# Folding the projection's bias into the weights of a graph-attention kernel

## The chip, the cores and the metric

The kernel runs on one core of one Trainium2 chip. The metric is the device time of one execution in microseconds (us), given as the median of several runs, with the lowest and the highest beside it. Engines are called by their short names: PE (TensorE), DVE (VectorE), ACT (ScalarE), POOL (GpSimd) and SP (SyncE, which only issues transfers here).

## The reference

The input x has 10,000 rows of 512 numbers; `src` and `dst` list 10,000 edges, sorted by `dst`. The block is a graph attention followed by a small feed-forward part:

```
xn    = layernorm(x)                          # (x - mean) * rstd, per row
Wx[h] = xn @ Ws[h] + Wb[h]                    # 8 heads, 512 -> 64 each
s     = leaky_relu(Wx[dst] . a1 + Wx[src] . a2 + a_b)
alpha = softmax of s over the edges that share a dst
x1    = x + segment_sum(alpha * Wx[src])      # the heads side by side, 512 columns
out   = x1 + ffn(layernorm(x1))               # 512 -> 64 -> 512, quantised weights and activations
```

The projection is computed for the source row of each edge: 80 tiles of 128 edges, each a 128x512 by 512x512 product, to which the 512 numbers of the bias are added.

## The kernel before, in words

Five instruction streams (POOL L474, ACT L602, PE L755, DVE L921, SP L372) are written out by hand and meet only at semaphores. An engine works its stream strictly in order, so a wait holds back all that stands behind it on that engine. The kernel has four stretches.

**Setup.** SP loads the first rows of x, the indices, the attention vectors and the weights `Wsb` (128 x 4 x 512: the 512 input rows in four chunks). DVE and POOL multiply the weights with the attention vectors (L982, L506) and DVE reduces them to the score weights `wts`. PE averages these over the input rows (L796, a product with a matrix of 1/512), DVE subtracts the average (L1000), splits the result in a high and a low part, `wparts` (L1003, L1004), and raises `wts_ready`, for which PE waits at L798 before stage 1 goes on. ACT rounds `Wsb` to the high part `Whi` (L640) after its first group; POOL later forms the low part `Wlo` (L545).

**Stage 1, 20 groups of four row tiles.** For each tile PE transposes the rows (L765), ACT copies the result as a high part `xThi` (`high1`, L607), DVE subtracts it to get the low part (L942) and takes statistics (L939); for each group PE multiplies both parts with `wparts` (L783) and folds the scores back (L788). In ACT's stream the order is `group1(-1)`, `Whi` (L640), `group1(0)`, `group1(1)`, then a loop. `group1(g)` holds the four `high1` copies of group g+1. At the end DVE computes mean and 1/std of all rows and writes two tables of scores (`tables`, L1035); the source table also holds the two numbers with which ACT normalises a gathered row, -mean*rstd and rstd. SP stores the tables to memory (L416).

**POOL beside stage 1.** POOL's stream after the weights product is: 64 indirect scatters, one per column of edges (L517, `EARLY` = 64); 8 indirect gathers of rows of x (L526); `Wlo` (L545); five small instructions that split the bias into three bf16 rows, `bpart` (L549 to L553); the gates (L556, L557); then it waits for the tables.

**Stage 2, 20 groups of four edge tiles.** POOL issues 12 indirect gathers per group (4 from each score table, L531 and L536, and 4 of rows of x, L526), one or two groups ahead. Per tile ACT normalises (`norm_tile`, L658), PE transposes (L821), ACT and DVE split in high and low parts (L664, L1093), and PE projects in `project` (L824): 8 products with `Whi` and `Wlo` (L831, L832), 4 with the low part (L835) and one with the three bias rows (L836). DVE weighs the result from PSUM and carries the running sum (L1153, L1156, L1163). A short repair of rows that cross partitions follows (L1224 to L1248).

**Stage 3, 40 steps of two tiles,** gathers the finished rows (L598) and computes the feed-forward part.

Of the kernel before, what the change touches and what calls it, by code (L numbers as in the profile page):

```python
# [17 lines left out]
ALU = mybir.AluOpType  # L18
ACT = mybir.ActivationFunctionType
# [3 lines left out]
BF16 = mybir.dt.bfloat16  # L23
I32 = mybir.dt.int32

P = 128
# [43 lines left out]
def build(nc, x, src, dst, Ws, Wb, a_w, a_b, w_up, w_down, out):  # L70
    N, D = x.shape
    H, _, DH = Ws.shape
    F = w_up.shape[0]
    E = src.shape[0]
    C = D // P
# [22 lines left out]
    with ExitStack() as ctx:  # L98
        def sb(name, shape, dt=F32):
            return ctx.enter_context(nc.sbuf_tensor(name, shape, dt))  # L100

        def sem(name):
            return ctx.enter_context(nc.semaphore(name))
# [7 lines left out]
        misc_ps = bank[6:8]  # L111
# [6 lines left out]
        inv_d = sb("inv_d", [P, P])  # L118
        epsT = sb("epsT", [P, 1])
        warm = sb("warm", [P, 2])  # L120
        magicN = sb("magicN", [P, 1])
        onesB = sb("onesB", [P, P], BF16)

        Wsb = sb("Wsb", [P, C, H, DH])
        awb = sb("awb", [P, H, 2 * DH])
        wbb = sb("wbb", [P, D])
        abb = sb("abb", [P, H])
        prod = sb("prod", [P, C, H, DH])
        Whi = sb("Whi", [P, C, D], F32R)
# [4 lines left out]
        s_sb = sb("s_sb", [4 * H, 2, GR * P])  # L134
        zrow = sb("zrow", [P, RW])
        const_s = sb("const_s", [P, H])
        bpart = sb("bpart", [1, 3, D], BF16)
        brest = sb("brest", [1, D])
        brow = sb("brow", [3, D], BF16)

        dst_i = sb("dst_i", [P, ET], I32)
        nxt_i = sb("nxt_i", [P, ET], I32)
# [18 lines left out]
        xTlo = sb("xTlo", [P, 2, C, GR * P], F32R)  # L161
# [6 lines left out]
        meanT = sb("meanT", [P, NT])  # L168
# [3 lines left out]
        rstdT = sb("rstdT", [P, NT])  # L172
        dst_tab = sb("dst_tab", [P, NT, H])
        src_tab = sb("src_tab", [P, NT, SW])
# [11 lines left out]
        vbuf = sb("vbuf", [P, 2, D])  # L186
# [47 lines left out]
        W_in = [sem(f"W_in{c}") for c in range(C)]  # L234
# [16 lines left out]
        prod2_ready = sem("prod2_ready")  # L251
        Whi_ready = sem("Whi_ready")
        Wlo_ready = sem("Wlo_ready")
        bparts_ready = sem("bparts_ready")
        brow_in = sem("brow_in")
        gcol_ready = sem("gcol_ready")
        gates_ready = sem("gates_ready")
        wsum_ready = sem("wsum_ready")
# [114 lines left out]
        def _(sp):  # L373
# [42 lines left out]
                sp.dma_start(tab[0:FULL * P, :].rearrange("(p j) w -> p j w", j=FULL), sbt[:, 0:FULL, :]).then_inc(done, 16)  # L416
                sp.dma_start(tab[FULL * P:N, :], sbt[P - TN:P, FULL, :]).then_inc(done, 16)

            sp.wait_ge(bparts_ready, 1)
            for k in range(3):  # L420
                sp.dma_start(brow[k:k + 1, :], bpart[:, k, :]).then_inc(brow_in, 16)

            def rows_store(G, b):
                sp.wait_ge(group_done, G + 1)
                sp.dma_start(rows_v[:, bass.ds(G * GR, GR), :], row[:, b, :, :]).then_inc(rows_out[b], 16)
# [49 lines left out]
        def _(gp):  # L475
# [65 lines left out]
            for b in range(2):  # L541
                gather_x(b, b)

            gp.wait_ge(Whi_ready, 1)
            gp.tensor_tensor(Wlo[:], Wsb[:].rearrange("p c h d -> p c (h d)"), Whi[:].bitcast(F32), ALU.subtract).then_inc(Wlo_ready, 1)  # L545

            gp.wait_ge(bias_in, 32)
            gp.sem_inc(pool_gate, 1)
            ch.link(gp.tensor_copy(bpart[:, 0, :], wbb[0:1, :]))  # L549
            ch.link(gp.tensor_tensor(brest[:], wbb[0:1, :], bpart[:, 0, :], ALU.subtract))  # L550
            ch.link(gp.tensor_copy(bpart[:, 1, :], brest[:]))
            ch.link(gp.tensor_tensor(brest[:], brest[:], bpart[:, 1, :], ALU.subtract))
            gp.tensor_copy(bpart[:, 2, :], brest[:]).then_inc(bparts_ready, 1)  # L553

            gp.wait_ge(gcol_ready, 1)
            ch.link(gp.memset(gates[:], -BIG))  # L556
# [46 lines left out]
        def _(act):  # L603
# [11 lines left out]
            def group1(g, b):  # L615

                more, last = not isinstance(g, int) or g + 1 < NG1, x_in[:, 2 * (1 - b) + 1, 1, :]

                def col(tab):
                    return tab[:, bass.ds(g + 1, 1)]  # L620

                if more:
                    for r in range(GR):
                        wait(act, s1_done, g)
                        high1(GR * (g + 1) + r, 1 - b, r)
                        if r == GR - 2:
                            act.activation(junk[:, 0, :], last, ACT.Identity, accum_out=col(xsum)).then_inc(sum1_done, 1)
                    act.wait_ge(sum1_done, g + 2)
                    act.activation(col(xneg), col(xsum), ACT.Copy, scale=-1.0 / D).then_inc(neg1_done, 1)
                if not isinstance(g, int) or g >= 0:  # L630
                    scores1(g, b)
                if more:
                    act.wait_ge(neg1_done, g + 2)
                    act.activation(junk[:, 1, :], last, ACT.Square, bias=col(xneg), accum_out=col(xsq)).then_inc(sq1_done, GR)

            group1(-1, 1)

            for c in range(C):
                act.wait_ge(W_in[c], 16)
            act.activation(Whi[:], Wsb[:].rearrange("p c h d -> p c (h d)"), ACT.Copy).then_inc(Whi_ready, 1)  # L640
            group1(0, 0)
            group1(1, 1)
            with act.Fori(1, NG1 // 2 - 1) as i:
                group1(2 * i, 0)
                group1(2 * i + 1, 1)
# [110 lines left out]
        def _(pe):  # L756
# [38 lines left out]
            for c in range(C):  # L795
                mm = pe.matmul(misc_ps[0][:, 0:2 * H], inv_d[:], wts[:, c, :], start=(c == 0), stop=(c == C - 1))  # L796
            mm.then_inc(wmean_ready, 1)
            pe.wait_ge(wts_ready, 1)  # L798
            group1(0, 0, 16)
            group1(1, 1, 32)  # L800
# [23 lines left out]
            def project(t, r):  # L824

                pe.wait_ge(hi2_done, t + 1)
                wait(pe, v_done, t - 1)
                ps = proj_ps[r % 2]
                for c in range(C):
                    hi = xThi[:, r % 2, c, 0:P]  # L830
                    pe.matmul(ps[:], hi, Whi[:, c, :], start=(c == 0), stop=False)  # L831
                    pe.matmul(ps[:], hi, Wlo[:, c, :], start=False, stop=False)  # L832
                pe.wait_ge(lo2_done, t + 1)
                for c in range(C):
                    pe.matmul(ps[:], xTlo[:, r % 2, c, 0:P], Whi[:, c, :], start=False, stop=False)  # L835
                pe.matmul(ps[:], onesB[0:3, :], brow[:], start=False, stop=True).then_inc(mm_done, 1)  # L836


            pe.wait_ge(aux_ready, 2)
# [2 lines left out]
            for c in range(C):  # L842
                mm = pe.transpose(misc_ps[1].bitcast(BF16)[0:F, c * P:(c + 1) * P], dn_t[:, c, :], identB[:])
            mm.then_inc(aux_done, 1)
            pe.wait_ge(brow_in, 48)
            pe.wait_ge(Wlo_ready, 1)
            turn2(0, 0)
            for t in range(GR):
# [73 lines left out]
        def _(ve):  # L922
            ch = Chain(ve, dve_chain)
            ve.memset(inv_d[:], 1.0 / D)
            ve.memset(onesB[:], 1.0)
            ve.memset(epsT[:], LN_EPS)
            ve.memset(magicN[:], -MAGIC)
            ve.memset(mrun[:], 0.0)
# [51 lines left out]
            for c in range(C):  # L980
                ve.wait_ge(W_in[c], 16)
                mark = ch.mark(ve.tensor_tensor(prod[:, c, :, :], Wsb[:, c, :, :], awb[:, :, 0:DH], ALU.mult))  # L982
                if c > 0:
# [16 lines left out]
            ch.link(ve.tensor_tensor(wts[:], wts[:], misc_ps[0][:, 0:2 * H].unsqueeze(1).to_broadcast([P, C, 2 * H]),  # L1000
                                     ALU.subtract))

            ch.link(ve.tensor_copy(wparts[:, :, 0:2 * H], wts[:]))  # L1003
            ve.tensor_tensor(wparts[:, :, 2 * H:4 * H], wts[:], wparts[:, :, 0:2 * H].bitcast(F32),  # L1004
                             ALU.subtract).then_inc(wts_ready, 1)

# [28 lines left out]
            def tables(lo, hi):  # L1035
                tiles = (slice(None), slice(lo, hi))
                rb = rstdT[tiles].unsqueeze(2).to_broadcast([P, hi - lo, H])
                ch.mark(ve.scalar_tensor_tensor(src_tab[:, lo:hi, H], meanT[tiles], -0.5, rstdT[tiles], ALU.mult, ALU.mult))
                ch.mark(ve.tensor_copy(src_tab[:, lo:hi, H + 1], rstdT[tiles]))
                ch.link(ve.tensor_tensor(dst_tab[tiles], raw_s[:, lo:hi, 0:H], rb, ALU.mult))  # L1040
                ch.mark(ve.tensor_tensor(dst_tab[tiles], dst_tab[tiles], const_s[:].unsqueeze(1).to_broadcast([P, hi - lo, H]), ALU.add))
                return ve.tensor_tensor(src_tab[:, lo:hi, 0:H], raw_s[:, lo:hi, H:2 * H], rb, ALU.mult)
# [297 lines left out]
```

## Time and profile before

| | us |
|---|---|
| median of 3 runs | 771.87 |
| lowest, highest | 768.05, 774.06 |
| the profiled execution, its own time | 773.41 |
| its span, first to last instruction | 771.5 |

| stretch of the profile (us) | PE busy | DVE busy | ACT busy | POOL busy |
|---|---|---|---|---|
| 34.3 to 114.5 (80.2), stage 1 | 79.83 | 76.12 | 68.85 | 61.88 |
| 129.6 to 451 (321.4), stage 2 while gathers are issued | 290.18 | 224.70 | 106.16 | 250.79 |
| 480 to 771 (291), stage 3 | 167.14 | 241.21 | 240.10 | 81.75 |

Times are counted from the start of the span. A row of a timeline gives the start, the duration, the engine, the line, the operation with its output and inputs, and in square brackets how long the engine was idle before it and what ended that. Matmuls overlap one another, so the distance between two starts says more than the duration of one. On POOL about 0.3 us marked `issue` follows each indirect transfer.

### The profile page before, as it was taken

To read this page: it belongs to the slowest core of one execution; us is meant where nothing else is said; L and a number is where in the kernel's file an instruction comes from. 1 tells how busy PE (TensorE), PEld (TensorE's weight loads), DVE (VectorE), ACT (ScalarE), POOL (GpSimd) and SP (SyncE) were. 2 spreads that over 40 slices of the span, in tenths; PEclk is the share of its full clock that TensorE was granted. 3 is DMA by queue.
4 is the path that set the end of the run, shared out by engine and by line. 5 is a ranking of instruction groups with operands and counts; after the bars stand their busy time and mean duration, and the time that the engine had idled before them with its cause. 6 is when DMAs were issued, how large, how long until landed. Compare 5 with 4: busy or idle time off the path is not lost. (4 is left out here: it accounts for less than half of the span.)

```text
span 771.5 us, 11795 instructions
## 1 busy us (share of the span) xinstructions
PE 580.3 (75%) x2838; PEld 396.0 (51%) x2838; DVE 601.1 (78%) x1748; ACT 440.3 (57%) x913; POOL 444.7 (58%) x435
## 2 busy tenths in 40 slices
PE   1999993898999999999998994056566665665665
PEld 1777762565776666666666663033333333333332
DVE  7899998485867777667776675379888898898896
ACT  3688881332333333333323331299888898898894
POOL 5777785777777777777777775533333332223300
PEclk9999996799999999999999998555555555555555
DMA  8577771036354433444433444458777787787712
GB/s 235 171 223 223 224 241 39 4 113 222 119 175 131 138 113 113 141 142 142 136 114 113 144 136 160 133 147 246 236 238 234 234 246 235 230 244 230 220 81 107
DMA packets 47596, 130.66 MB, mean 169 GB/s; under 512 B 18540, under 2 KB 18540, under 8 KB 45142
## 3 DMA queue, kind: packets, MB, share of 16 engines
q1 hardware_dynamic: 26790, 86.52, 33.4%
q0 software_dynamic: 20784, 43.91, 22.3%
q14 instruction: 16, 0.13, 0.1%
q8 instruction: 6, 0.10, 0.1%
HBM read 87.29 MB, written 43.45 MB: 169 GB/s over the span
## 5 line engine op out<-in xcount | busy, mean ns | idle before, releaser
L598 POOL DMA_INDIRECT row<-edge_rows,last_sb x80 | 80.8, 1009 | 163.8 <-DVE negm L1276 148.4
L831 PE MATMUL bank_pair<-Whi,xThi 128*128 128x512 f32 x320 | 135.8, 424 | 24.9 <-DVE vbuf L1156 24.9
L664 ACT ACTIVATE xThi<-bank_pair 128x512 fp32r<-128x512 f32 x80 | 47.7, 597 | 150.3 <-PE bank_pair L821 150.3
L832 PE MATMUL bank_pair<-Wlo,xThi 128*128 128x512 f32 x320 | 128.9, 403 | 0.0
L531 POOL DMA_INDIRECT ssrc<-src_table,gather_i x80 | 88.7, 1109 | 31.3 <-issue 22.5
L536 POOL DMA_INDIRECT sdst<-dst_table,gather_i x80 | 86.7, 1084 | 24.4 <-issue 24.4
L526 POOL DMA_INDIRECT xg<-in_x,gather_i x80 | 83.4, 1042 | 24.4 <-issue 24.4
L517 POOL DMA_INDIRECT last_edge<-scat x80 | 80.7, 1009 | 24.3 <-issue 24.3
L658 ACT ACTIVATE xn<-xg,ssrc 128x512 f32<-128x512 f32 x80 | 64.6, 808 | 45.5 <-DMA xg<-in_x,gather_i 30.8
L835 PE MATMUL bank_pair<-Whi,xTlo 128*128 128x512 f32 x320 | 87.7, 396 | 0.0
L889 PE MATMUL bank_pair<-identF,vbuf 128*128 128x128 f32 x160 | 39.3, 427 | 61.8 <-ACT vbuf L716 61.8
L831 PEld LDWEIGHTS bank_pair<-Whi,xThi 128*128 128x128 f32 x320 | 61.8, 193 | 39.9 <-ACT xThi L664 17.9
L889 PEld LDWEIGHTS bank_pair<-identF,vbuf 128*128 128x128 f32 x160 | 31.4, 224 | 79.0 <-ACT vbuf L716 45.0
L889 PE MATMUL bank_pair<-identF,carry 128*128 128x128 f32 x160 | 39.1, 426 | 40.0 <-ACT carry L716 40.0
L832 PEld LDWEIGHTS bank_pair<-Wlo,xThi 128*128 128x128 f32 x320 | 62.1, 194 | 11.4
L835 PEld LDWEIGHTS bank_pair<-Whi,xTlo 128*128 128x128 f32 x320 | 60.4, 189 | 14.6
L1093 DVE TENSOR_TENSOR xTlo<-bank_pair,xThi 128x512 fp32r<-128x512 f32 x80 | 54.6, 683 | 15.8 <-ACT xThi L664 15.7
L1104 DVE COPY score<-mrun 128x8 f32<-128x8 f32 x20 | 4.1, 204 | 75.6 <-DMA sdst<-dst_table,gather_i 75.6
L889 PEld LDWEIGHTS bank_pair<-identF,carry 128*128 128x128 f32 x160 | 31.4, 224 | 57.1 <-ACT carry L716 34.8
L1153 DVE TENSOR_TENSOR carry<-row,wc 128x512 f32<-128x512 f32 x80 | 54.8, 685 | 3.1 <-issue 1.7
L1156 DVE TENSOR_TENSOR vbuf<-bank_pair,wc 128x512 f32<-128x512 f32 x80 | 54.6, 682 | 2.1 <-PE bank_pair L836 2.1
L942 DVE TENSOR_TENSOR xTlo<-bank_pair,xThi 128x512 fp32r<-128x512 f32 x80 | 52.5, 677 | 4.7 <-ACT xThi L607 3.7
(231 smaller groups left out, 1329.9 us busy)
## 6 DMA issues: line engine op xcount, KB each, us to landing
x_in<-in_x SPq DMA_DIRECT2D x59, 512.0 KB, 5.0
edge_rows<-row SPq DMA_DIRECT2D x19, 1056.0 KB, 4.0
out<-prod SPq DMA_DIRECT2D x39, 512.0 KB, 3.7
xg<-in_x SPq DMA_DIRECT2D x19, 512.0 KB, 4.6
last_edge<-scat POOLq DMA_INDIRECT x80
xg<-in_x,gather_i POOLq DMA_INDIRECT x80, 3.7
ssrc<-src_table,gather_i POOLq DMA_INDIRECT x80, 2.6
sdst<-dst_table,gather_i POOLq DMA_INDIRECT x80
```

Of the source, the lines that this page charges most:

```text
L517: gp.indirect_dma_start(last_edge, bass.IndirectOffsetOnAxis(ap=scat[:, t, 0:1], axis=0), scat[:, t, 1:2], None, bounds_check=lim_nodes, o ...
L526: gp.indirect_dma_start(xg[:, b, r, :], None, x, bass.IndirectOffsetOnAxis(ap=gather_i[:, G, 1, r:r + 1], axis=0), bounds_check=lim_nodes, ...
L531: gp.indirect_dma_start(ssrc[:, b, r, :], None, src_table, bass.IndirectOffsetOnAxis(ap=gather_i[:, G, 1, r:r + 1], axis=0), bounds_check= ...
L536: gp.indirect_dma_start(sdst[:, b, r, :], None, dst_table, bass.IndirectOffsetOnAxis(ap=gather_i[:, G, 0, r:r + 1], axis=0), bounds_check= ...
L598: gp.indirect_dma_start(rg_pair(a)[:, k, :], None, rows, bass.IndirectOffsetOnAxis(ap=last_sb[:, 2 * q + k:2 * q + k + 1], axis=0), bounds ...
L658: act.activation(xn[:, r % 2, :], xg[:, b, r, :], ACT.Identity, bias=ssrc[:, b, r, H:H + 1], scale=ssrc[:, b, r, H + 1:H + 2]).then_inc(no ...
L831: pe.matmul(ps[:], hi, Whi[:, c, :], start=(c == 0), stop=False)
L832: pe.matmul(ps[:], hi, Wlo[:, c, :], start=False, stop=False)
L835: pe.matmul(ps[:], xTlo[:, r % 2, c, 0:P], Whi[:, c, :], start=False, stop=False)
L889: mm = pe.transpose(bank_pair[0][:, k, c * P:(c + 1) * P], qm_tile(b1, k)[:, c * P:(c + 1) * P], identF[:])
L1093: ve.tensor_tensor(xTlo[view], xt_ps[r % 2].rearrange("p (c n) -> p c n", c=C), xThi[view].bitcast(F32), ALU.subtract).then_inc(lo2_done, 1)
L1153: ch.mark(ve.tensor_tensor(heads(carry[:, r % 2, :]), heads(prev), over(wc[:, b, 1, :, r + 1], DH), ALU.mult))
```

## The change: what it does

A normalised row has mean zero, so a constant added to every entry of it adds that constant times the sum over input rows of each column of the weights. The source table now holds 1 - mean*rstd, so the normalised rows come out plus one (`tables` writes the first number and then adds 1.0 to it). For the added one to give the bias and nothing else, the weights are shifted column by column: each column of `Wsb` gets `Wb/512 - mean of the column`. Then (xn + 1) times the shifted weights is xn times the weights plus the bias.

PE averages the columns with four fp32 products of 512 columns behind the products of L796 (`Wmean_ready`). DVE waits for them between L1000 and L1003, forms the shift in `vbuf`, copies `wparts` and raises `shift_ready`. POOL adds the shift to the four chunks of `Wsb` (`shifted`), in the place ahead of `Wlo`, behind the scatters and the gathers of x. ACT forms `Whi` from the shifted weights: that instruction moves from behind `group1(-1)` to behind `group1(1)` and waits for all four additions. The three bias rows, the five POOL instructions that split them, their three transfers on SP, the constant `onesB` and the product of L836 are gone.

```diff
@@ SP
-            sp.wait_ge(bparts_ready, 1)
-            for k in range(3):
-                sp.dma_start(brow[k:k + 1, :], bpart[:, k, :]).then_inc(brow_in, 16)
@@ POOL, behind the 64 scatters and the 8 gathers of x
+            gp.wait_ge(shift_ready, 1)
+            for c in range(C):
+                w = Wsb[:, c, :, :].rearrange("p h d -> p (h d)")
+                gp.tensor_tensor(w, w, vbuf[:, 0, :], ALU.add).then_inc(shifted, 1)
             gp.wait_ge(Whi_ready, 1)
             gp.tensor_tensor(Wlo[:], Wsb[:]..., Whi[:].bitcast(F32), ALU.subtract).then_inc(Wlo_ready, 1)
-            gp.wait_ge(bias_in, 32)
-            gp.sem_inc(pool_gate, 1)
-            ch.link(gp.tensor_copy(bpart[:, 0, :], wbb[0:1, :]))
-            ch.link(gp.tensor_tensor(brest[:], wbb[0:1, :], bpart[:, 0, :], ALU.subtract))
-            ch.link(gp.tensor_copy(bpart[:, 1, :], brest[:]))
-            ch.link(gp.tensor_tensor(brest[:], brest[:], bpart[:, 1, :], ALU.subtract))
-            gp.tensor_copy(bpart[:, 2, :], brest[:]).then_inc(bparts_ready, 1)
@@ ACT
             group1(-1, 1)
 
-            for c in range(C):
-                act.wait_ge(W_in[c], 16)
-            act.activation(Whi[:], Wsb[:].rearrange("p c h d -> p c (h d)"), ACT.Copy).then_inc(Whi_ready, 1)
             group1(0, 0)
             group1(1, 1)
+            act.wait_ge(shifted, C)
+            act.activation(Whi[:], Wsb[:].rearrange("p c h d -> p c (h d)"), ACT.Copy).then_inc(Whi_ready, 1)
             with act.Fori(1, NG1 // 2 - 1) as i:
@@ PE
             mm.then_inc(wmean_ready, 1)
+            for c in range(C):
+                mm = pe.matmul(misc_ps[1], inv_d[:], Wsb[:, c, :, :].rearrange("p h d -> p (h d)"), start=(c == 0), stop=(c == C - 1))
+            mm.then_inc(Wmean_ready, 1)
             pe.wait_ge(wts_ready, 1)
@@ PE, project
-                    pe.matmul(ps[:], xTlo[:, r % 2, c, 0:P], Whi[:, c, :], start=False, stop=False)
-                pe.matmul(ps[:], onesB[0:3, :], brow[:], start=False, stop=True).then_inc(mm_done, 1)
+                    mm = pe.matmul(ps[:], xTlo[:, r % 2, c, 0:P], Whi[:, c, :], start=False, stop=(c == C - 1))
+                mm.then_inc(mm_done, 1)
@@
-            pe.wait_ge(brow_in, 48)
             pe.wait_ge(Wlo_ready, 1)
@@ DVE
-            ve.memset(onesB[:], 1.0)
@@
+            ve.wait_ge(Wmean_ready, 1)
+            ch.mark(ve.scalar_tensor_tensor(vbuf[:, 0, :], wbb[:], 1.0 / D, misc_ps[1], ALU.mult, ALU.subtract))
             ch.link(ve.tensor_copy(wparts[:, :, 0:2 * H], wts[:]))
+            ve.sem_inc(shift_ready, 1)
@@ DVE, tables
-                ch.mark(ve.scalar_tensor_tensor(src_tab[:, lo:hi, H], meanT[tiles], -0.5, rstdT[tiles], ALU.mult, ALU.mult))
+                ch.link(ve.scalar_tensor_tensor(src_tab[:, lo:hi, H], meanT[tiles], -0.5, rstdT[tiles], ALU.mult, ALU.mult))
+                ch.mark(ve.tensor_scalar(src_tab[:, lo:hi, H], src_tab[:, lo:hi, H], 1.0, None, ALU.add))
```

## Rows read from the trace of the kernel before

**Rows 1.** The page: busy tenths in 40 slices of 19.3 us, granted PE clock.

```profile
PE   1999993898999999999998994056566665665665
POOL 5777785777777777777777775533333332223300
PEclk9999996799999999999999998555555555555555
```

**Rows 2.** Busy time by stretch: length, PE, PEld, DVE, ACT, POOL, PE clock, DMA.

```profile
34.30:114.50 80.20, 79.83 (x540) 59.20 (x538) 76.12 (x138) 68.85 (x171) 61.88 (x62) 1.00 0.79 232
129.60:451.00 321.40, 290.18 (x1295) 206.31 (x1293) 224.70 (x580) 106.16 (x172) 250.79 (x232) 0.97 0.42 127
480.00:771.00 291.00, 167.14 (x800) 98.06 (x800) 241.21 (x893) 240.10 (x523) 81.75 (x81) 0.50 0.67 206
```

**Rows 3.** Groups of instructions on POOL, 125 to 452 us: busy, mean ns, idle before.

```profile
L531 POOL DMA_INDIRECT ssrc<-src_table,gather_i x80 | 88.7, 1109 | 31.3 <-issue 22.5 <-DMA src_table<-src_tab 7.2 <-DVE expin L1120 1.5
L536 POOL DMA_INDIRECT sdst<-dst_table,gather_i x80 | 86.7, 1084 | 24.4 <-issue 24.4
L526 POOL DMA_INDIRECT xg<-in_x,gather_i x72 | 75.3, 1046 | 21.9 <-issue 21.9
```

**Rows 4.** Waits of the whole span: who waited for what, us, times, longest.

```profile
DVE score L1104 <- DMA sdst<-dst_table,gather_i: 75.6, 19, 6.8
```

**Rows 5.** Timeline of POOL, 12 to 117 us (start, duration, both us).

```profile
12.08 7.06 POOL L506 TENSOR_TENSOR xg<-Wsb,awb 128x512 f32<-128x512 f32 x4 [6.68 <-DMA Wsb<-in_L_gnn_Ws]
...
19.32 1.08 POOL L517 DMA_INDIRECT last_edge<-scat  x1 [0.18 <-issue]
...
100.29 0.98 POOL L517 DMA_INDIRECT last_edge<-scat  x1 [0.30 <-issue]
...
110.77 1.00 POOL L526 DMA_INDIRECT xg<-in_x,gather_i  x1 [0.30 <-issue]
111.79 4.60 POOL L545 TENSOR_TENSOR Wlo<-Wsb,Whi 128x2048 fp32r<-128x2048 f32 x1
```

**Rows 6.** Timeline of ACT, 15 to 40 us.

```profile
15.29 1.91 ACT L640 ACTIVATE Whi<-Wsb 128x2048 fp32r<-128x2048 f32 x1 [4.67 <-DMA Wsb<-in_L_gnn_Ws]
...
34.28 1.58 ACT L607 ACTIVATE xThi<-bank_pair 128x512 fp32r<-128x512 f32 x3
...
39.01 1.58 ACT L607 ACTIVATE xThi<-bank_pair 128x512 fp32r<-128x512 f32 x3 [0.21 <-PE bank_pair L765]
```

**Rows 7.** Timeline of PE, 19 to 48 us and 472 to 474 us.

```profile
19.97 1.89 PE L796 MATMUL bank_pair<-wts,inv_d 128*128 128x16 f32 x8 [11.23 <-DVEq L990]
23.02 3.68 PE L765 MATMUL bank_pair<-identF,x_in 128*128 128x128 f32 x16 [1.16 <-DVE wparts L1004]
...
38.31 2.02 PE L765 MATMUL bank_pair<-identF,x_in 128*128 128x128 f32 x16
...
472.85 1.12 PE L872 MATMUL bank_pair<-tailrow,cmask 128*128 128x512 f32 x2 [2.49 <-DVEq L1229]
```

**Rows 8.** Timelines of DVE, ACT and POOL, 114 to 123 us, and that stretch's busy time.

```profile
114.58 1.95 DVE L1019 TENSOR_TENSOR meanT<-bn_all 128x60 f32<-128x60 f32 x1
...
117.33 1.03 DVE L1022 TENSOR_SCALAR meanT<-xsum 128x20 f32<-128x20 f32 x1
...
118.35 0.21 DVE L1024 SCALAR_TENSOR_TENSOR difT<-difT 128x60 f32<-128x60 f32 x1
...
119.13 0.36 ACT L649 ACTIVATE stdT<-varT,epsT 128x80 f32<-128x80 f32 x1 [3.36 <-DVE varT L1025]
...
117.08 1.23 POOL L550 TENSOR_TENSOR brest<-wbb,bpart 1x512 f32<-1x512 f32 x1
...
122.53 0.28 DVE L1038 SCALAR_TENSOR_TENSOR src_tab<-meanT,rstdT 128x72 f32<-128x72 f32 x1
...
114.58:122.53 7.95, 4.89 (x24) 3.53 (x24) 7.28 (x12) 3.52 (x5) 7.46 (x8) 0.83 0.00 0
```

**Rows 9.** Timeline of PE, 304 to 309 us: one tile's distance.

```profile
304.56 0.39 PE L836 MATMUL bank_pair<-brow,onesB 3*128 3x512 bf16 x1
...
304.88 0.66 PE L821 MATMUL bank_pair<-identF,xn 128*128 128x128 f32 x4
...
308.57 0.66 PE L821 MATMUL bank_pair<-identF,xn 128*128 128x128 f32 x4
```

**Rows 10.** Timelines of SP and POOL at the end of stage 2.

```profile
471.84 0.33 SPq L441 DMA_DIRECT2D edge_rows<-row  x1
...
473.58 0.57 POOL L579 MEMSET fixrow<- 128x528 f32 x1
475.13 1.05 POOL L583 DMA_INDIRECT fixrow<-edge_rows,fix_idx  x1 [0.98 <-DMA edge_rows<-row]
```

More of the change, by code:

```diff
@@ L121, in build @@
         magicN = sb("magicN", [P, 1])
-        onesB = sb("onesB", [P, P], BF16)
         Wsb = sb("Wsb", [P, C, H, DH])
@@ L136, in build @@
         const_s = sb("const_s", [P, H])
-        bpart = sb("bpart", [1, 3, D], BF16)
-        brest = sb("brest", [1, D])
-        brow = sb("brow", [3, D], BF16)
         dst_i = sb("dst_i", [P, ET], I32)
@@ L253, in build @@
         Wlo_ready = sem("Wlo_ready")
-        bparts_ready = sem("bparts_ready")
-        brow_in = sem("brow_in")
+        Wmean_ready = sem("Wmean_ready")
+        shift_ready = sem("shift_ready")
+        shifted = sem("shifted")
         gcol_ready = sem("gcol_ready")
```

## The prediction, made before the changed kernel was run

> **What bounds the kernel now.** I read the slices of the page first [rows 1]. PE is full to about 115 us, thins out, is nearly full again to 470 us, stops, and ends at half clock in stage 3. POOL is busy at seven to eight tenths right through stages 1 and 2, which deserves a closer look for an engine that only issues transfers. Then the busy times by stretch [rows 2]. In stage 1 PE works 79.83 of 80.2 us and DVE 76.12: PE sets the pace, DVE is close behind. In stage 2 no engine is full by this view: PE has 290 of 321 us, POOL 251.
>
> The groups of POOL in stage 2 [rows 3] settle that. 232 gathers take 88.7 + 86.7 + 75.3 = 250.7 us, and nearly all idle time in front of them is called issue, that is, POOL's own gap from one indirect transfer to the next: 22.5 + 24.4 + 21.9 = 68.8 us. Together 319.5 of 321.4 us. So POOL issues without a pause and paces stage 2. The other side of this is DVE, which waits once per group for the gathered scores, 75.6 us in 19 waits [rows 4], and holds PE behind it. In stage 3 [rows 2] DVE and ACT have 241 and 240 of 291 us, and nothing there is edited.
>
> Last, the two streams between which the change lays a new dependence. POOL's timeline [rows 5]: after the four weight products it issues 64 scatters from 19.32 us and 8 gathers of x; the last begins at 110.77 us, and `Wlo` at 111.79 us is the first work behind them. From 19.32 to 111.79 are 92.5 us for 72 transfers, 1.28 us each. ACT's timeline [rows 6]: `Whi` is made at 15.29 us, and the `high1` copies of group 3, the first thing behind `group1(1)`, start at 34.28 us.
>
> **The new wait.** ACT now stands behind `group1(1)` until POOL has made its four additions, and POOL comes to these only behind its 72 transfers, at 111.79 us. That is the change's main term.
> - The additions: no 128x512 addition on POOL exists here. `Wlo` is a subtraction of the same kind on four times the columns, 4.60 us [rows 5], so 1.15 us each. The weight products on POOL took 7.06 us for four, 1.77 each, while DVE multiplied beside them. During the additions DVE stands still (it waits for ACT's copies), so I take 4.7 us, and keep 7.1 us as the other end. They end at 116.5 us.
> - `Whi` takes 1.91 us [rows 6]: ACT is free at 118.4 us.
> - What is late: the copies of group 3, at 118.4 instead of 34.28 us, **84.1 us**. Behind them on ACT stand all further copies, sums and scores of 17 groups. DVE waits for the copies; PE has one group of transposes done ahead, no more, and waits for DVE. PE was full between 34.3 and 114.5 us [rows 2], so the remaining 17 groups cannot be made up; nothing in them became shorter.
>
> **The front.** PE gets four fp32 products of 512 columns on the way to `wts_ready`. One such product (two instructions) took 1.12 us [rows 7], so 4 to 4.5 us at that speed. PE has stood idle 11 us there, and its first sixteen transposes took 3.68 against 2.02 us later [rows 7], so a good part may run at half speed: up to 8.5 us. DVE adds one 128x512 operation, 0.7 us. Stage 1 starts 4 to 9 us later. This costs nothing as long as the wait for POOL covers it: ACT reaches its new wait at 38 to 43 instead of 34 us, and the wait ends at 118. Without that cover it would cost 3 to 8 us.
>
> **After the wait.** PE has stood for some 75 us and begins slowly: one group's transposes cost 3.68 - 2.02 = 1.7 us more. In that group ACT and DVE have little slack, but its first transposes overlap their copies; between 0 and 3 us I take 0.5.
>
> **A refund.** At the end of stage 1 DVE's statistics run beside POOL's `Wlo`, the bias pieces and the gates. From L1019 to L1038 it takes 7.95 us, with 12 DVE instructions of 7.28 us in all, though a lone one such as L1024 takes 0.21 us; L1022, on 20 columns, takes 1.03 us and ends within 0.1 us of POOL's L550 [rows 8]. In the changed kernel POOL is done with `Wlo` and the gates by about 125 us and idle when DVE comes to the statistics at about 199 us. Twelve instructions at some 0.26 us from start to start, and 0.45 us for ACT's square root and its hand-over between them (0.36 us busy [rows 8]), are 3.6 us: the refund is **4.4 us**, between 0 (if the length is DVE's own) and 5. The Trainium skill's page "SBUF — State Buffer", section "SBUF: two separate sides", has it that DVE and GpSimd share one pair of ports as an exclusive lock, so that the later instruction waits for the whole of the other. By that rule the whole excess goes; by the bound without it none does, which would make the sum 4.4 us larger. The rows agree with the rule.
>
> **Small parts.** `tables` runs twice, each time with one more DVE instruction and a wait: about 0.25 us for each, from L1024 and L1038 [rows 8], **+0.5 us**. The bias pieces, their three transfers on SP and `onesB` were beside other work: POOL waits for the tables afterwards 7.2 us [rows 3] anyway, and SP has nothing to store until DVE has finished a first group of stage 2. Nothing.
>
> **Stage 2.** The bias product costs PE 304.88 - 304.56 = 0.32 us of a tile of 3.69 us [rows 9], in 80 tiles 25.6 us. POOL paces the stage, so what PE saves turns into waiting for gathers: 0. Only behind the last gather, at 451 us, does PE's tile time show, some six tiles or 1.9 us. But POOL then waits for the stored rows with only 0.98 us of idle time in front of it [rows 10]; before that it had its own 16 scatters. So **-1.0 us**. Stage 3: 0.
>
> **Sum:** 84.1 + 0.5 - 4.4 + 0.5 - 1.0 = +79.7 us on the profiled execution's 773.4 us, 853.1 us. That execution is 1.5 us above the median of the runs shown; against the median 851.6, so **852 us**.
>
> **The rivals.**
> - *Stage 2 gets shorter too.* If PE were the limit of stage 2, all 80 x 0.32 us would come back: 852 - 24.6 = 827 us. For it: PE is busy 90% of the stretch [rows 2] and DVE's backlog behind each gather is worked off at PE's pace. Against: POOL has no pause [rows 3]. 4 in 100.
> - *Fewer collisions between DVE and POOL.* The gathers average 1109, 1084 and 1046 ns where undisturbed ones take 1000 [rows 3, 5]: 8.7 + 6.7 + 3.3 = 18.7 us, which is on the pace of stage 2. With PE faster, DVE's small operations shift in time. If all moved out of POOL's way, 852 - 18.7 = 833 us; if they met twice as often, 871. I expect a few us either way, since DVE starts each group when a gather lands and so keeps its phase. The same page and section of the Trainium skill say that a DVE operation using both ports keeps GpSimd from writing descriptors; by that rule this is the mechanism. 5 in 100 for over 10 us lower, 2 in 100 for over 10 us higher.
> - *PE stays slow after the long wait.* In stage 3 its granted clock stays at 0.50, 1.2 GHz, for 291 us after a pause [rows 1, 2]. Transposes at that speed took 3.68 for 2.02 us; a stage-1 group of 4.73 us (39.01 - 34.28 [rows 6]) would become about 8.6, and 17 groups cost 66 us more: 918 us. Against: in stage 1 PE came to speed after its first transposes, while it had unbroken work [rows 7], and the rest of stage 1 is such work. 2 in 100.
> - *No wait, and so not slower.* The place is ACT's wait for `shifted`. It decides nothing only if POOL ends the four additions before ACT arrives, at 38 to 43 us. POOL would need its 72 transfers done within about 17 us of 19.32, 0.24 us each instead of 1.28. Then the time is 772 + 4 - 1 = 775 us, and with PE's saving from stage 2 also kept, 750 us. The busy part of a transfer alone is 0.98 us. 2 in 100 in all.
>
> My forecast keeps 85 in 100.
>
> **The numbers.** The range takes in 2.4 us for slower additions, 2.5 for the slow start, 4.4 for a refund that fails, a few us of collisions either way and the spread of runs, -4 to +2 us: **842 to 865 us**. The rivals outside it have about 15 in 100, and a little of my own case. About 1% is what a measurement of this kernel tells from no change. Faster by over 1% 0.01, within 1% 0.01, slower by over 1% 0.98.
>
> **What would show it.** In the profile of the changed kernel: ACT's `Whi` at 116 to 117 us, released by POOL, with ACT, DVE and PE empty for 70 to 80 us before it; POOL's scatters unchanged at 1.28 us; the four additions at 1.15 us each right behind the last gather; the first gather of scores at about 209 us instead of 129.6; the distance from L1019 to L1038 at about 3.6 us; then a stage 2 of the same length in which PE is less busy by some 25 us and POOL still has no pause; the same length of stage 3. It would be wrong if POOL's stream reached the additions early, or if stage 2 changed its length by more than 5 us.

## The result, and the profile after

| | before | changed |
|---|---|---|
| median of 4 runs each, us | 770.79 | 845.89 |
| lowest, highest | 768.05, 774.06 | 843.41, 849.45 |
| the profiled execution, its own time | 773.41 | 845.7 |
| its span | 771.5 | 844.0 |

The changed kernel is slower: ratio 1.0976, 95% interval 1.0916 to 1.1036. The medians differ by 75.1 us, the two profiled executions by 72.3 us. The forecast was 852 us, in a range of 842 to 865.

The page of the changed kernel shows the hole without any search (busy tenths in 40 slices of 21.1 us, then the granted clock of PE).

```profile
PE   2900039996687988888978988914666666666665
DVE  7500039998486777677757766926988889888896
ACT  2300048885232433333323323308989899898995
POOL 6777770000777777777777777745322233222300
PEclk7955559998798999989999989955555555555555
```

In the third to fifth slices PE, DVE and ACT read 0 while POOL reads 7; then POOL reads 0 for four slices while the others work at stage 1. Before, all four worked side by side [rows 1].

Timeline of ACT in the changed kernel (start, duration, then what ended the idle time in front):

```profile
36.94 0.18 ACT L623 ACTIVATION_READ_ACCUMULATOR junk<-x_in,xneg 128x1 f32 x1
116.75 1.91 ACT L630 ACTIVATE Whi<-Wsb 128x2048 fp32r<-128x2048 f32 x1 [79.63 <-POOL Wsb L540]
118.56 1.55 ACT L596 ACTIVATE xThi<-bank_pair 128x512 fp32r<-128x512 f32 x3
```

ACT waits 79.63 us for POOL's additions, and the copies of group 3 come at 118.56 us, 84.3 us later than at 34.28 us [rows 6]. Timeline of POOL in the same kernel:

```profile
110.78 0.99 POOL L519 DMA_INDIRECT xg<-in_x,gather_i  x1 [0.30 <-issue]
111.80 4.92 POOL L540 TENSOR_TENSOR Wsb<-Wsb,vbuf 128x512 f32<-128x512 f32 x4
118.73 4.54 POOL L542 TENSOR_TENSOR Wlo<-Wsb,Whi 128x2048 fp32r<-128x2048 f32 x1 [2.02 <-ACT Whi L630]
...
209.24 1.05 POOL L524 DMA_INDIRECT ssrc<-src_table,gather_i  x1 [84.47 <-DMA src_table<-src_tab]
```

The last gather in front of the additions starts within 0.01 us of its time before [rows 5]: POOL's stream has not moved, only what hangs on it. The first score gather of stage 2 comes at 209.24 instead of 129.60 us, +79.64. From there on the changed kernel is shorter than before. The next table splits the profiles of all kernels that issue twelve gathers per group and at most one bias product per tile at four instructions of POOL: the first score gather, the last gather of x, the gather of the repair and the first gather of stage 3 (the experiments are described below).

| us | start of first score gather | to last gather of x | to repair | to first gather of stage 3 | to the end |
|---|---|---|---|---|---|
| before | 129.60 | 320.03 | 25.50 | 13.30 | 283.07 |
| before, second profile | 130.69 | 319.14 | 26.24 | 15.08 | 281.65 |
| changed | 209.24 | 318.90 | 24.91 | 11.66 | 279.29 |
| changed, second profile | 209.17 | 318.34 | 25.06 | 12.42 | 280.41 |
| additions behind 8 scatters | 132.55 | 317.27 | 24.84 | 11.78 | 280.76 |
| additions behind 32 scatters | 163.08 | 315.60 | 24.85 | 11.46 | 280.51 |
| `Whi` late | 138.39 | 318.42 | 26.07 | 13.51 | 280.11 |
| before, no bias product | 129.08 | 320.07 | 25.93 | 15.12 | 280.80 |
| before, small work early | 126.39 | 320.19 | 25.48 | 13.20 | 281.84 |
| before, no bias at all | 128.35 | 317.22 | 24.83 | 11.40 | 280.40 |
| additions and small work early | 130.01 | 316.24 | 24.83 | 11.47 | 280.55 |

The whole loss lies in the first column. The last column runs the same code in all kernels and spreads over 3.8 us: of the 3.8 us by which the first two profiles differ there, the second ones leave 1.2.

### The profile page after: what moved, and what is told of

Same layout as the page of the kernel before. It is cut to its first block and busy times, and to the rows that moved or that the text cites. A ratio compares the mean times of both kernels' runs of the same rounds, so it can differ in the third digit from the quotient of the medians.

```text
span 844.0 us, 11648 instructions
## 1 busy us (share of the span) xinstructions
PE 563.0 (67%) x2766; PEld 406.4 (48%) x2766; DVE 597.2 (71%) x1750; ACT 439.8 (52%) x913; POOL 443.1 (52%) x434
## 5 line engine op out<-in xcount | busy, mean ns | idle before, releaser
L822 PE MATMUL bank_pair<-Whi,xThi 128*128 128x512 f32 x320 | 140.9, 440 | 45.2 <-DVE vbuf L1149 45.2
L823 PE MATMUL bank_pair<-Wlo,xThi 128*128 128x512 f32 x320 | 134.4, 420 | 0.0
L652 ACT ACTIVATE xThi<-bank_pair 128x512 fp32r<-128x512 f32 x80 | 47.8, 598 | 128.8 <-PE bank_pair L812 126.1
L931 DVE TENSOR_TENSOR xTlo<-bank_pair,xThi 128x512 fp32r<-128x512 f32 x80 | 52.6, 677 | 84.1 <-ACT xThi L596 83.1
L753 PE MATMUL bank_pair<-identF,x_in 128*128 128x128 f32 x320 | 42.9, 289 | 84.6 <-DVE xTlo L931 77.7
L822 PEld LDWEIGHTS bank_pair<-Whi,xThi 128*128 128x128 f32 x320 | 64.4, 201 | 60.7 <-issue 38.0
L826 PE MATMUL bank_pair<-Whi,xTlo 128*128 128x512 f32 x320 | 92.7, 414 | 0.0
L753 PEld LDWEIGHTS bank_pair<-identF,x_in 128*128 128x128 f32 x320 | 37.1, 148 | 87.4 <-DVE xTlo L931 79.5
L826 PEld LDWEIGHTS bank_pair<-Whi,xTlo 128*128 128x128 f32 x320 | 64.6, 202 | 16.2
L823 PEld LDWEIGHTS bank_pair<-Wlo,xThi 128*128 128x128 f32 x320 | 65.3, 204 | 12.1
L879 PEld LDWEIGHTS bank_pair<-identF,carry 128*128 128x128 f32 x160 | 31.4, 223 | 55.2 <-ACT carry L704 32.9
L596 ACT ACTIVATE xThi<-bank_pair 128x512 fp32r<-128x512 f32 x80 | 43.9, 600 | 26.7 <-PE bank_pair L753 26.6
```

Source lines behind the costliest of these rows:

```text
L753: mm = pe.transpose(xt_ps[r][:, c * P:(c + 1) * P], x_in[:, slot, r % 2, c * P:(c + 1) * P], identF[:])
L826: mm = pe.matmul(ps[:], xTlo[:, r % 2, c, 0:P], Whi[:, c, :], start=False, stop=(c == C - 1))
L879: mm = pe.transpose(bank_pair[0][:, k, c * P:(c + 1) * P], qm_tile(b1, k)[:, c * P:(c + 1) * P], identF[:])
```

## The experiments

**Theory.** ACT's wait for `shifted` ties ACT to a place in POOL's stream that POOL reaches only behind 72 indirect transfers; that is the loss, and the dropped product brings nothing, as POOL paces stage 2. **Rivals:** the new work costs by itself (fp32 products, additions); PE stays slow after a stop; PE paces stage 2, so that the product must show.

### Additions behind the 8th scatter

```diff
-            for t in range(EARLY):
+            for t in range(8):
+                scatter_last(t)
+            gp.wait_ge(shift_ready, 1)
+            for c in range(C): ...        # the four additions
+            for t in range(8, EARLY):
                 scatter_last(t)
...
-            gp.wait_ge(shift_ready, 1)     # gone from its place ahead of Wlo
```

> The changed kernel with POOL's four additions placed behind the 8th scatter instead of behind the 64 scatters and 8 gathers. Theory (ACT's wait for POOL's place in its stream is the whole loss): POOL adds from about 29.6 to 34.5 us, ACT reaches its wait at 37 us and does not stop; what is left of the change is 3 to 4.5 us of front, 0.5 us in the tables, -1 for statistics that still collide with Wlo, and -1 to -3 around the end of stage 2: 770 to 775 us, the same as the kernel before. Rival (the loss is in the change's own work, the fp32 products, the additions on POOL or a slower stage 2): it stays well above 800 us.

Measured: median 770.05 us against 772.85 for the kernel before on the same chip, ratio 0.9968 (0.9949 to 0.9987). With the order of POOL's stream alone changed, the whole loss is gone. ACT's timeline in this kernel:

```profile
37.44 0.18 ACT L625 ACTIVATION_READ_ACCUMULATOR junk<-x_in,xneg 128x1 f32 x1
37.53 1.90 ACT L632 ACTIVATE Whi<-Wsb 128x2048 fp32r<-128x2048 f32 x1
39.34 1.52 ACT L598 ACTIVATE xThi<-bank_pair 128x512 fp32r<-128x512 f32 x3
```

`Whi` carries no bracket: ACT does not stop. The copies of group 3 are 5.1 us later than before, 3.2 us for the front (ACT arrives at 37.5 instead of 34.3 us) and 1.9 us for `Whi`, which now stands where PE is already the pace. The new work by itself is worth these 5 us at that place, not 75. At the first score gather 2.95 us of them are left, since DVE's statistics, which start later beside less work of POOL, take 4.98 instead of 7.95 us.

### Additions behind the 32nd scatter

> The changed kernel with POOL's additions behind the 32nd scatter. Theory: POOL reaches them at 60.4 us, ends at 65.3, ACT's copies of group 3 start at 67.2 instead of 34.3 us, +32.9; the statistics of stage 1 then fall where POOL is idle, -4.4; +0.5 and -1 to -4 as before: 795 to 799 us, 48 us under the changed kernel for 40 transfers fewer ahead of the additions (51.3 us, less what the refund leaves). Rival (a fixed cost of the wait, or PE that stays slow after any stop): over 810 us.

The same edit with 32 in place of 8; one run. Measured 797.25 us. ACT's wait in it:

```profile
64.78 1.91 ACT L632 ACTIVATE Whi<-Wsb 128x2048 fp32r<-128x2048 f32 x1 [26.71 <-POOL Wsb L519]
66.59 1.55 ACT L598 ACTIVATE xThi<-bank_pair 128x512 fp32r<-128x512 f32 x3
```

The copies of group 3 come 32.3 us later than before (32.9 were expected), and the time lies 48.6 us under the changed kernel's, for 52 us that the copies are earlier. The loss goes with the number of transfers ahead of the additions, and the run leaves no room for a fixed cost of stopping of more than a few us.

### `Whi` at the end of stage 1

```diff
             group1(0, 0)
             group1(1, 1)
-            act.wait_ge(shifted, C)
-            act.activation(Whi[:], ...).then_inc(Whi_ready, 1)
             with act.Fori(1, NG1 // 2 - 1) as i:
...
             group1(NG1 - 2, 0)
+            act.wait_ge(shifted, C)
+            act.activation(Whi[:], ...).then_inc(Whi_ready, 1)
             act.wait_ge(var_ready, 1)
```

> The changed kernel with ACT's Whi and its wait moved from behind group1(1) to the end of stage 1, just ahead of the wait for the variances; POOL's additions stay at 112 to 117 us. Theory: ACT gets there at 117 us, when the additions have just ended, so no stop; 770 to 774 us, with DVE's statistics beside POOL's Wlo again. Rival (POOL's late additions cost by themselves, as Wlo, the gates and the score gathers stand behind them): 5 us or more above that, the first score gather later than 134 us.

Measured: 775.84 us against 772.85, ratio 1.0042 (1.0018 to 1.0067). Moving the waiting instruction cures the loss as moving the awaited one does, but 2 us above the range expected. The first score gather comes at 138.39 us, where later than 134 was named as the sign of the rival (late additions cost by themselves), while the time stays under the rival's 5 us. DVE and POOL at the end of stage 1:

```profile
123.04 0.27 DVE L1010 TENSOR_TENSOR meanT<-bn_all 128x60 f32<-128x60 f32 x1
...
127.14 2.28 DVE L1021 TENSOR_TENSOR stdT<-rstdT 128x80 f32<-128x80 f32 x1
...
130.94 0.28 DVE L1029 SCALAR_TENSOR_TENSOR src_tab<-meanT,rstdT 128x72 f32<-128x72 f32 x1
```
```profile
124.83 4.50 POOL L542 TENSOR_TENSOR Wlo<-Wsb,Whi 128x2048 fp32r<-128x2048 f32 x1 [8.55 <-ACT Whi L634]
```

DVE's statistics take 7.90 us from the first to the tables, as long as before (7.95), so they do not explain the 2 us. They are made up otherwise, though: DVE waits 2.10 us for a square root that stands behind `Whi` on ACT, and a product of two 80-column operands takes 2.28 us and ends at 129.42, as `Wlo` ends at 129.33. What differs is that they start 8.5 us later than before, at 123.04 instead of 114.58 us: ACT's copies of group 3 start 4.3 us later (38.56 us; the fp32 products took 6.61 us in this profile), and PE waits 1.85 us for rows of x on the way, which it did not in the first profile of before (in the second, shown below, it waits 1.83 us). The rest of the 8.5 us, and which part of it comes from the late additions, is not settled.

### The kernel before without the bias product

```diff
                 for c in range(C):
-                    pe.matmul(ps[:], xTlo[...], Whi[:, c, :], start=False, stop=False)
-                pe.matmul(ps[:], onesB[0:3, :], brow[:], start=False, stop=True).then_inc(mm_done, 1)
+                    mm = pe.matmul(ps[:], xTlo[...], Whi[:, c, :], start=False, stop=(c == C - 1))
+                mm.then_inc(mm_done, 1)
```

> The kernel before without the product with the bias rows (L836); the bias is left out of the projection, all else stays. Theory (POOL's gathers pace stage 2): 0 to -3 us, stage 2 while gathers are issued within 2 us of its 321 us, PE 25 us less busy. Rival (PE paces stage 2): -25 us, 746 us. Rival (fewer collisions of DVE with POOL): the gathers' mean falls to about 1000 ns and the time by up to 19 us.

Measured: 771.18 us against 772.85, ratio 0.9988 (0.9969 to 1.0007): no difference. Its busy times while gathers are issued (columns as in [rows 2]):

```profile
129.10:450.00 320.90, 270.18 (x1214) 216.22 (x1214) 225.19 (x579) 106.11 (x172) 250.52 (x232) 0.90 0.41 127
```

PE is 20 us less busy than before and POOL is as busy (250.52 against 250.79). The stretch has the same length to 0.1 us: this is the work that the change aimed at, and taking it away is worth nothing here. The gathers' means are 1127, 1079 and 1031 ns, 250.7 us in sum as before, so collisions did not move either.

### Eight gathers per group, with and without the product

The kernel before, with the target table's scores gathered for two groups only, and then the same without the product.

```diff
                 gather_src(G, b)
-                gather_dst(G, b)
                 gather_x(G, b)
...
-                ve.wait_ge(dst_got[b], 16 * GR * turn + 16 * GR)
+                ve.wait_ge(dst_got[b], 16 * GR)
```

> The kernel before with 8 instead of 12 gathers per group in stage 2: the scores of the target table are gathered for the first two groups only and used for all, so the weights of the other groups are not the reference's. Theory (POOL paces stage 2 at 12 x 1.38 us per group, PE is next at 4 x 3.69 = 14.8 us): stage 2 falls to PE's pace, -30 to -38 us: 733 to 741 us. Rival (something else, such as the transfers' landing or DVE's order, holds it): under 10 us gained.

> The kernel with 8 gathers per group, and also without the product with the bias rows (bias left out, target scores of the first two groups used for all). Theory: now that PE paces stage 2, the dropped product shows: 80 x 0.32 = 25 us less than with 8 gathers and the product, a little less if DVE or ACT comes in between: 710 to 722 us. Rival (the product is hidden whatever paces the stage): the same as with 8 gathers and the product, within 3 us.

Measured: 742.42 us with the product (ratio 0.9626, 0.9592 to 0.9661), 707.34 us without (0.9155, 0.9123 to 0.9187), against 771.98. Both lie just outside what was expected: 1.4 us above the first range, 2.7 us below the second. Taking a third of POOL's gathers away gains 29.6 us, and POOL now stands idle 80.6 us before its score gathers (marked issue) instead of 22.5, so POOL was the pace. With POOL out of the way the product is worth 35.1 us, where it was worth nothing before. PE's timelines, with the product and without, from one tile's transposes to the next:

```profile
304.91 0.66 PE L820 MATMUL bank_pair<-identF,xn 128*128 128x128 f32 x4
...
308.62 0.55 PE L820 MATMUL bank_pair<-identF,xn 128*128 128x128 f32 x3
```
```profile
302.65 0.60 PE L820 MATMUL bank_pair<-identF,xn 128*128 128x128 f32 x4
...
305.88 0.60 PE L820 MATMUL bank_pair<-identF,xn 128*128 128x128 f32 x4
```

3.71 and 3.23 us: the product costs 0.48 us of a tile, not the 0.32 us that the distance between two starts gave [rows 9]. The rest lies around it: about 0.10 us in the four products ahead, 0.05 us in the transposes behind. PE's weight loads in the kernel with eight gathers and the product:

```profile
307.05 0.89 PEld L834 LDWEIGHTS bank_pair<-Whi,xTlo 128*128 128x128 f32 x4
...
308.30 0.09 PEld L835 LDWEIGHTS bank_pair<-brow,onesB 3*128 3x128 bf16 x1 [0.37 <-issue]
...
308.62 0.42 PEld L820 LDWEIGHTS bank_pair<-identF,xn 128*128 128x128 f32 x4 [0.23 <-issue]
```

The loader stands still 0.37 us before the bf16 weights and 0.23 us before the next fp32 ones. Without the product it starts to load the transposes' weights at 305.65 us, 0.23 us before the transposes start.

### The bias product four times

> The kernel before with the product of the bias rows issued four times per tile, so the bias goes in four times. A tile costs PE 3.69 + 3 x 0.32 = 4.65 us, a group 18.6 us, above POOL's 16.0 to 16.6 us per group. Theory (a maximum of two paces): PE takes over, stage 2 becomes 80 x 4.65 = 372 us instead of 334, +30 to +38 us: 801 to 810 us, and POOL now shows waits for DVE's scores. Rival (the product costs its 0.32 us whatever else runs): +77 us, 848 us. Rival (it is never on the path): under 775 us.

One run: 793.73 us, 20 us above the kernel before, against 30 to 38 expected. From one tile's transposes to the next PE takes 4.35 us:

```profile
303.46 0.65 PE L821 MATMUL bank_pair<-identF,xn 128*128 128x128 f32 x4
...
307.81 0.44 PE L821 MATMUL bank_pair<-identF,xn 128*128 128x128 f32 x2
```

Three more products add 4.35 - 3.70 = 0.65 us, 0.22 us each, not 0.32: one product more among its like costs 0.22 us, the first one 0.48. A group takes 17.4 us, now above POOL's pace of some 16.6 (12 gathers at 1.38 us), so PE takes over: DVE's wait for target scores falls from 75.6 to 9.6 us. The forecast that POOL would show waits for DVE's scores is borne out weakly, with 29.3 us of issue before the score gathers instead of 22.5. The theory of two paces holds with the right price; both rivals (848 us, under 775 us) are out.

### Small work early in POOL's stream

First the kernel before with `Wlo`, the bias pieces and the gates moved from behind the gathers to behind the 20th scatter, then the same move (without bias pieces) on top of the additions behind the 8th.

```diff
+            for t in range(20):
+                scatter_last(t)
+            (Wlo, the five bias pieces, the gates)
-            for t in range(EARLY):
+            for t in range(20, EARLY):
                 scatter_last(t)
...
-            (Wlo, the five bias pieces, the gates, behind gather_x)
```

> The kernel before with Wlo, the five bias pieces and the gates moved on POOL from behind the gathers to behind the 20th scatter; nothing else differs. Theory (the refund): from L1019 to L1038 of before, 7.95 us, falls to about 3.5 us, so the first score gather comes at about 125 us instead of 129.6 and the time falls by 4 to 4.5 us, 768 us against 772.9. Rival (that length is DVE's own): no change.

> The changed kernel with the additions behind the 8th scatter, and Wlo and the gates behind the 20th instead of behind all scatters and gathers. POOL then issues gathers, and reads nothing else, while DVE computes its statistics. Theory (DVE's long statistics are its waits for POOL's Wlo and its neighbours): the stretch from the first statistic to the tables falls from 4.98 us with the additions at 8 to about 3.5, and the time by 1 to 2 us, 768 to 769 us. Rival (an indirect transfer on POOL holds DVE up as well): no change, within 0.5 us of the kernel with the additions at 8.

Measured: 769.61 us, ratio 0.9962 (0.9940 to 0.9984), and 766.93 us, ratio 0.9936 (0.9912 to 0.9960), both against 771.98. DVE's timeline in the first of them:

```profile
114.36 0.27 DVE L1021 TENSOR_TENSOR meanT<-bn_all 128x60 f32<-128x60 f32 x1
...
117.83 0.29 DVE L1040 SCALAR_TENSOR_TENSOR src_tab<-meanT,rstdT 128x72 f32<-128x72 f32 x1
```

The same instructions that took 7.95 us before [rows 8] take 3.47 us, 4.5 us less, while POOL issues gathers beside them: indirect transfers do not hold these up, `Wlo` and its neighbours do. The first score gather moves by 3.2 us only, and the median by 2.4, where 4 to 4.5 were expected. In the second kernel the stretch is 3.61 us, and its 766.93 us lie 1 us under the range expected. It is the fastest that computes the whole reference, 0.6% under the kernel before. How its 5 us divide was not taken apart; the product alone gave nothing in the kernel before.

### A second profile of each

> The kernel before, unchanged, for a second profile. The changed kernel's profile is 3.8 us shorter from the first gather of stage 3 to the end, 1.6 us shorter in the repair and 1.1 us shorter between the first and the last gather of stage 2, though only the repair's start has anything edited near it. Theory (the first profile of before was a long one): stage 3 comes out at 279 to 282 us instead of 283.1. Rival (the change makes stage 3 shorter): 283 us again.

> The changed kernel, unchanged, for a second profile. Theory: the same within 1 us up to the first score gather (209.2 us), and up to 4 us of spread behind it. Rival (the stretches behind are as fixed as the front): all of them within 0.5 us of the first profile.

Before came out at 774.73 us, with 281.65 us in stage 3 and 319.14 in stage 2; the changed kernel at 847.09 us, with 209.17 us at the first score gather. In the changed kernel the front repeats to 0.1 us. In the kernel before it does not: the first score gather comes at 130.69 instead of 129.60 us, and what lies ahead of it is made up otherwise, as DVE's timeline shows:

```profile
117.84 0.76 DVE L1019 TENSOR_TENSOR meanT<-bn_all 128x60 f32<-128x60 f32 x1 [0.18 <-ACT junk L634]
...
123.58 0.29 DVE L1038 SCALAR_TENSOR_TENSOR src_tab<-meanT,rstdT 128x72 f32<-128x72 f32 x1
```

The statistics start 3.3 us later and take 5.74 instead of 7.95 us. POOL's small work ends at about the same time in both profiles (122.4 and 122.7 us), so a later DVE meets less of it. The stretches behind spread by a few us. The bet on stage 3 held: 281.65 and 280.41 us, 1.2 apart.

### Before with no trace of the bias

> The kernel before without any trace of the bias rows: no product, no splitting on POOL, no transfers on SP, no onesB; the bias is left out of the projection. From the first to the last gather, stage 2 takes 319.1 to 320.2 us in the four profiles whose tables and bias pieces are those of before, and 315.6 to 318.9 in the six with the folded bias, though the product alone makes no difference. Theory A (the pieces that are gone, or the places in memory that move with them): stage 2 falls to 318 us or less, the repair to about 12 us. Theory B (the tables or the order of the folded kernel): stage 2 stays at 319 to 320 us. Time: 4 to 5 us of statistics are partly back, as POOL has less beside them, so 766 to 770 us.

Measured: 763.19 us against 771.36, ratio 0.9887 (0.9862 to 0.9913). From the first to the last gather it takes 317.22 us, the repair 11.40. That is theory A: with the product alone gone these were 320.07 and 15.12, with the pieces gone too they fall to the values of most folded kernels. The time fell by 8.2 us, 3 us below the range expected, where the product alone gave 1.7. Two reservations: each kernel here has one profile, or two, and the folded kernel with `Whi` late repairs in 13.51 us, as long as the kernels with the pieces (13.20 to 15.12). Which of the pieces does it, or whether the tiles' places in memory do, these runs do not tell; none of the pieces runs at that time any more.

## Why the prediction was right, point by point

- **The wait.** Predicted: the copies of group 3 at 118.4 us, +84.1. Measured 118.56, +84.3. The four additions took 4.92 us (4.7 taken), `Whi` 1.91. The two experiments that moved one side of the wait and the one that moved it half-way show this cause.
- **The front.** Predicted 4 to 9 us for PE and DVE, hidden by the wait. The fp32 products took 5.14 us, and the first transposes of stage 1 came 5.2 us late. But ACT reached its wait at 37.1 us, earlier than the 38 to 43 predicted. PE came out of the products at full speed (granted clock 0.50 at 22 to 24 us, 1.00 from 26 us on), and its next sixteen transposes took 1.97 us instead of 3.68 [rows 7]. In the second profile of before, where these took 3.67 us, the granted clock beside them was 0.50. PE in the changed kernel:

```profile
21.70 5.14 PE L787 MATMUL bank_pair<-Wsb,inv_d 128*128 128x512 f32 x8
28.18 1.97 PE L753 MATMUL bank_pair<-identF,x_in 128*128 128x128 f32 x16 [1.34 <-DVE wparts L996]
...
119.92 4.11 PE L753 MATMUL bank_pair<-identF,x_in 128*128 128x128 f32 x16 [77.70 <-DVE xTlo L931]
...
126.80 1.97 PE L753 MATMUL bank_pair<-identF,x_in 128*128 128x128 f32 x16
```

- **The slow start after the wait.** 0.5 us taken. PE's transposes did take 4.11 us there, but PE had a group done ahead: the first statistic came at 198.21 instead of 114.58 us, +83.63, so the stop gave 0.65 us back instead of costing 0.5. In this pair the term had the wrong sign, by 1.2 us; as the same point differs by 3.3 us between the two profiles of before, its true size is not shown.
- **The refund.** Predicted 4.4 us. Timeline of DVE in the changed kernel:

```profile
198.21 0.28 DVE L1011 TENSOR_TENSOR meanT<-bn_all 128x60 f32<-128x60 f32 x1
...
198.91 0.19 DVE L1014 TENSOR_SCALAR meanT<-xsum 128x20 f32<-128x20 f32 x1
...
201.72 0.28 DVE L1030 SCALAR_TENSOR_TENSOR src_tab<-meanT,rstdT 128x72 f32<-128x72 f32 x1
```

  3.51 us instead of 7.95, a refund of 4.4; the 20-column instruction takes 0.19 us where it took 1.03 [rows 8]. That the size was met to 0.1 us is in part luck: in the second pair of profiles it is 5.74 and 3.49, a refund of 2.2. The prediction took it from one profile, and the stretch depends on how much of POOL's small work is still to come when DVE starts. The Trainium skill's page "SBUF — State Buffer", section "Who interferes with whom", adds to the rule quoted in the prediction that a DVE instruction with two SBUF inputs contends with a GpSimd instruction that reads SBUF, and one with at most one SBUF input outside the two-port modes does not. The traces agree: beside `Wlo`, whose two inputs lie in SBUF, L1021 of the kernel with a late `Whi` took 2.28 us, while DVE's subtraction with one input in PSUM takes its 0.67 us beside `Wlo` in the changed kernel too (at 120.38 us, `Wlo` runs from 118.73 to 123.27).
- **The tables.** +0.5 predicted; from the tables' first instruction to the first score gather 7.52 us instead of 7.07, +0.45.
- **Stage 2.** Predicted 0 while gathers are issued, -1.0 behind them. Measured -1.1 and -0.6 in the first profiles, -0.8 and -1.2 in the second ones. That the product brings nothing is shown by the kernel before without it. The step that failed is its price: 0.32 us was read off the distance from the product's start to the next one, and it costs 0.48 us. That error stayed without effect only because POOL paces the stage; the rival that priced it, 827 us, should have said 815.
- **Stage 3 and the repair.** Predicted 0. The profiles gave -3.8 and -1.6, the second ones -1.2 and -2.7. Stage 3's part is within its spread between kernels with the same code. For the bias pieces the prediction wrote "Nothing", as they run beside other work; the last experiment speaks against that. Without them and the product the kernel before is 8.2 us faster, without the product alone 1.7, and the shorter repair is part of it, by a way that stays open. In the first profiles stage 3 and the repair are most of what separates 852 from the measured 846 us; the range holds that only because it was left wide, not because these terms were foreseen.
- **The rivals.** PE did not stay slow: from the copies of group 3 to the first statistic pass 79.65 us, 80.30 before. No rule of collisions was needed: the gathers' means changed by -1.1 us in sum.

## What to carry to other kernels

Before a wait is laid between two engines, look up in the trace when the awaited engine comes to that place of its stream; here an engine that only issues transfers had 72 of them, 92 us, queued ahead of 5 us of work that three engines then waited for. An instruction taken from an engine that does not set the pace gained nothing here, though that engine was busy 90% of the stage: the same product was worth 0 us with twelve gathers per group and 35 us with eight. And GpSimd's arithmetic on SBUF is better placed where VectorE does not work on short SBUF operands; here that gave 2.4 us of 772.

## What the runs showed of the hardware that was not expected

- A single bf16 product of 512 columns and three rows between fp32 ones costs PE 0.48 us per tile, a further one like it 0.22 us. The loader of weights stands idle 0.37 and 0.23 us around it; that this is the reason for the higher price was not tested apart.
- A stop of 78 us left no lasting slowness on PE: sixteen transposes took 4.11 us (granted clock 0.50 at 120 to 123 us) and the next sixteen 1.97 us (1.00 from 124 us on). In stage 2 the granted clock was 0.91 in the changed kernel, where PE is busy 267.10 of 318.90 us, against 0.97 before, where it is busy 290.18 of 321.40 (0.90 and 270.18 in the kernel before without the product). This did not lengthen the stage, which POOL paces:

```profile
209.24:528.14 318.90, 267.10 (x1212) 213.94 (x1212) 223.38 (x576) 105.89 (x172) 248.48 (x231) 0.91 0.43 127
```

- From the first to the last gather, stage 2 takes 315.6 to 318.9 us in the seven profiles without the bias pieces and 319.1 to 320.2 in the four with them, though the pieces are done before it starts. The gap between the two groups is 0.2 us, less than the spread within either, so this is a hint and not a rule.
